# A decoder layer: context turned by VectorE in 32x32 blocks instead of by TensorE

## The diff under test

The context is fetched twice. Once, at a later step than before, as rows into `Cx`, for the addition alone. And once by column quarters: four transfers for each chunk, each of which puts 64 columns of all tokens on 32 partitions (`cq`, token within its block of 32 on the partition). One VectorE instruction then turns all 32x32 blocks of the chunk into `cT`. TensorE's `turn_context` and ScalarE's `put_context` are gone. Feature order within `cT` becomes even and odd features instead of lower and upper half, and the weights' slices follow it. Four key products are named for division between two half steps; the set has three entries, (0,0), (0,1) and (1,1).

```diff
-CTX_AT = {0: (12, 0), 1: (13, 0), 2: (20, 1), 3: (27, 1)}
+CTX_AT = {0: (11, 1), 1: (13, 0), 2: (20, 1), 3: (27, 1)}
-CTX_LOAD_AT = {0: 4, 1: 10, 2: 16, 3: 21}
-CTX1_AGAIN_AT = 20
+CTX_LOAD_AT = {0: 15, 1: 19, 2: 20, 3: 21}
+CTX_SPREAD_AT = {0: 10, 1: 11, 2: 16, 3: 16}
-           "context": {0}, "u": {(0, 0), (0, 1)}, "out": {(0, 1)}}
+           "keys": {(0, 0), (0, 1), (1, 1)}, "u": {(0, 0), (0, 1)}, "out": {(0, 1)}}
-        Cx1 = at(201728, "Cx1", [P, CB, D])
+        cq = [at(o, f"cq{c}", [P, CB * CB, D // CB]) for c, o in enumerate((205824, 201728, 205824, 189440))]
 # TensorE
-Wraw[:, 1, e, k * P:(k + 1) * P], Wraw[:, 0, e, :]      (the same for M with Wraw[:, 2, ...])
+Wraw[:, 1, e, k:D:KT], Wraw[:, 0, e, :]
-            def turn_context(c, bank, halves=(0, 1)):
...
-                for j in range(2 * halves[0], 2 * (halves[-1] + 1)):
-                    for k in range(KT):
-                        lo = (j % 2 * KT + k) * P
-                        r = t.transpose(ps[:, bank + j // 2, lo:lo + P], context_of(c)[:, j, k * P:(k + 1) * P], ident[:, :])
-                    if j % 2:
-                        r.then_inc(ctx_turned, 1)
+            def project_keys(c, e, bank, halves=(0, 1)):
+                t.wait_ge(cT_put, c + 1)
...
+                if (c, e) in DIVIDED["keys"]:
+                    for half in halves:
+                        cols = slice(2 * half * P, 2 * (half + 1) * P)
+                        for k in range(KT):
+                            r = t.matmul(ps[:, bank, cols], A_T[:, k, e * P:(e + 1) * P], cT[c % 2][:, k, cols],
+                                         start=(k == 0), stop=(k == KT - 1))
+                    if 1 in halves:
+                        r.then_inc(keys_made, 1)
+                    return
 # VectorE, at the places of CTX_AT, ahead of its other work there
+            def turn_context(c):
+                v.wait_ge(ctx_spread[c % 2], 16 * CB * (c // 2 + 1))
...
+                v.transpose(cT[c % 2][:, :, :].rearrange("p k (m t) -> p k m t", t=32),
+                            cq[c][:, :, :].rearrange("p m (i k) -> p k m i", k=KT)).then_inc(cT_put, 1)
 # ScalarE
-            def put_context(c, bank):
...
 # SyncE queue
+            def spread_context(c):
+                for r in range(CB):
+                    q.dma_start(cq[c][32 * r:32 * (r + 1), :, :],
+                                ctx_1024[c * CB:(c + 1) * CB, :, 64 * r:64 * (r + 1)].rearrange(
+                                    "b (m t) c -> t (b m) c", t=32)).then_inc(ctx_spread[c % 2], 16)
```

More of the change, by code:

```diff
@@ L296, in decoder_layer @@
         ctx_in = [sem(f"ctx_in{c}") for c in range(NC)]
-        ctx1_in = sem("ctx1_in")
+        ctx_spread = [sem(f"ctx_spread{p}") for p in range(2)]
         Wqk_loaded, Wv_loaded = sem("Wqk_loaded"), sem("Wv_loaded")
@@ L320, in decoder_layer @@
             sem(n) for n in ("o_clipped", "o_squared", "o_summed", "bp_added", "o_normed", "o_made"))
-        ctx_turned, cT_put, keys_made, kT_put, vals_made, u_put = (
-            sem(n) for n in ("ctx_turned", "cT_put", "keys_made", "kT_put", "vals_made", "u_put"))
+        cT_put, keys_made, kT_put, vals_made, u_put = (
+            sem(n) for n in ("cT_put", "keys_made", "kT_put", "vals_made", "u_put"))
         x_added, ctx_added, s_made, nm_made, p_exped, p_turned, pT_put = (
@@ L382, in down_bank @@
             return 2 + j if c == NC - 1 else 2 + j % 2
-        def context_of(c):
-            return Cx1[:, :, :] if c == 1 else rows(Cx, c)
         def parts(place, here, divided):
@@ L541, in multiply_a @@
                     for e in range(KT):
-                        r = t.matmul(ps[:, A_IN, k * D:(k + 1) * D], Wraw[:, 1, e, k * P:(k + 1) * P], Wraw[:, 0, e, :],
+                        r = t.matmul(ps[:, A_IN, k * D:(k + 1) * D], Wraw[:, 1, e, k:D:KT], Wraw[:, 0, e, :],
                                      start=(e == 0), stop=(e == KT - 1))
@@ L564, in multiply_m @@
                 for e in range(KT):
-                    r = t.matmul(ps[:, M_IN, half * D:(half + 1) * D], Wraw[:, 2, e, half * P:(half + 1) * P], WfT[:, e, :],
+                    r = t.matmul(ps[:, M_IN, half * D:(half + 1) * D], Wraw[:, 2, e, half:D:KT], WfT[:, e, :],
                                  start=(e == 0), stop=(e == KT - 1))
@@ L568, in multiply_m @@
                     r.then_inc(m_made, 1)
-            def turn_context(c, bank, halves=(0, 1)):
-                t.wait_ge(ctx_in[c], 16)
-                if c == 0 and 0 in halves:
+            def project_keys(c, e, bank, halves=(0, 1)):
+                t.wait_ge(cT_put, c + 1)
+                if (c, e) == (0, 0):
+                    t.wait_ge(a_put, 1)
                     t.wait_ge(rests, 16)
-                if c == 0 and 1 in halves:
+                if (c, e) == (0, 1):
                     t.wait_ge(vt_put, 6)
-                if c == 1:
+                if (c, e) == (1, 0):
                     t.wait_ge(kT_put, 1)
-                if c == 2:
+                if (c, e) in ((1, 1), (2, 0)):
                     t.wait_ge(norm.put, 10)
-                if c == 3:
-                    t.wait_ge(u_put, 4)
-                for j in range(2 * halves[0], 2 * (halves[-1] + 1)):
-                    for k in range(KT):
-                        lo = (j % 2 * KT + k) * P
-                        r = t.transpose(ps[:, bank + j // 2, lo:lo + P], context_of(c)[:, j, k * P:(k + 1) * P], ident[:, :])
-                    if j % 2:
-                        r.then_inc(ctx_turned, 1)
[L589 to L596, removed]
                 if (c, e) == (2, 1):
@@ L606, in project_values @@
             def project_values(c, i, bank, halves=(0, 1)):
-                t.wait_ge(cT_put, 2 * (c + 1))
+                t.wait_ge(cT_put, c + 1)
                 if c == 0 and i == 0:
@@ L677, in between @@
                         multiply_m(half)
-                for c, place in CTX_AT.items():
-                    for halves in parts(place, (s, a), c in DIVIDED["context"]):
-                        turn_context(c, 6, halves)
                 for c, places in KEYS_AT.items():
                     for e in range(KT):
-                        if (s, a) == places[e]:
-                            project_keys(c, e, KEYS_IN[c][e])
+                        for halves in parts(places[e], (s, a), (c, e) in DIVIDED["keys"]):
+                            project_keys(c, e, KEYS_IN[c][e], halves)
                 for c, places in U_AT.items():
@@ L698, in between @@
                         if c == 1:
-                            t.wait_ge(cT_put, 8)
+                            t.wait_ge(u_put, 4)
                         turn(norm, NC + c, 6, xn)
@@ L1116, in between @@
                     subtract_first(3, REST_AT.index((s, a)))
+                for c, place in CTX_AT.items():
+                    if (s, a) == place:
+                        turn_context(c)
                 if (s, a) == (STEPS - 1, 1):
@@ L1167, in turn_x3 @@
                             xq[c - 1][:, :, :].rearrange("p m (i k) -> p k m i", k=KT)).then_inc(x3_put, 1)
+            def turn_context(c):
+                v.wait_ge(ctx_spread[c % 2], 16 * CB * (c // 2 + 1))
+                if c == 0:
+                    v.wait_ge(v_made, 6)
+                if c == 1:
+                    v.wait_ge(qk_made, 4 * NC)
+                if c >= 2:
+                    v.wait_ge(vals_made, 2 * (c - 1))
+                v.transpose(cT[c % 2][:, :, :].rearrange("p k (m t) -> p k m t", t=32),
+                            cq[c][:, :, :].rearrange("p m (i k) -> p k m i", k=KT)).then_inc(cT_put, 1)
             def put_logits(n, chunks):
@@ L1558, in between @@
                     put_weights(M_T, M_IN, m_made, m_put_)
-                for c, place in CTX_AT.items():
-                    if (s, a_) == place:
-                        put_context(c, 6)
                 for c, places in KEYS_AT.items():
@@ L1792, in add_context @@
                     g.wait_ge(norm.normed, CB * NC + b + CB)
-                if b == CB:
-                    g.wait_ge(ctx1_in, 16)
+                    g.wait_ge(ctx_in[b // CB], 16)
                 g.tensor_tensor(X[:, b, :], X[:, b, :], Cx[:, b, :], ALU.add).then_inc(ctx_added, 1)
@@ L1952, in fetch_context @@
             def fetch_context(c):
-                q.dma_start(context_of(c), rows(cv, c)).then_inc(ctx_in[c], 16)
+                q.dma_start(rows(Cx, c), rows(cv, c)).then_inc(ctx_in[c], 16)
+            def spread_context(c):
[3 more added lines that the diff above has]
+                                    "b (m t) c -> t (b m) c", t=32)).then_inc(ctx_spread[c % 2], 16)
             def spread_x3(c):
@@ L2029, in sync_program @@
                 for c in range(NC):
-                    if s == CTX_LOAD_AT[c]:
-                        if c == 1:
+                    if s == CTX_SPREAD_AT[c]:
+                        if c == 0:
                             q.wait_ge(a_made, 1)
@@ L2034, in sync_program @@
```

(9 more changed lines are left out.)

## The computation

```python
def layer(x, ctx):                      # x, ctx: (16, 128, 256)
    x = x + diff_attention(layernorm(x))      # 16 heads, two softmaxes each
    x = x + cross_attention(layernorm(x), ctx, ctx)
    x = x + moe_ffn(layernorm(x))             # shared SwiGLU + 16 experts, top 2
    return x

def cross_attention(q, k, v):           # k = v = ctx
    qp, kp, vp = q @ Wq.T + bq, k @ Wk.T + bk, v @ Wv.T + bv
    attn = softmax((qp / 8.0) @ kp.T)
    return gelu((attn @ vp) @ Wf.T + bf) + v
```

## The kernel as it stood

| | before |
|---|---|
| time, median of 3 | 533.02 us |
| profiled execution: its time, its span | 535.37 us, 534.1 us |
| TensorE matmul busy | 512.5 us (96%) |
| VectorE busy | 329.1 us (62%) |
| ScalarE busy | 241.8 us (45%) |
| GpSimd busy | 220.1 us (41%) |
| chain that ended last | TensorE 70%, VectorE 14%, issue 5%, the SyncE queue 4%, ScalarE 3%, DMA 2% |
| mean granted TensorE clock | 0.993 of full speed |

### Its profile

How to read it: one execution, slowest core, us unless ns; L and a number is a source line. 1 busy time by engine, 2 the same in 40 slices (tenths; PEclk the granted TensorE clock), 3 DMA queues, 4 the chain that set the end, 5 groups by cost and what they waited for, 6 DMA issues and landing times.

```text
span 534.1 us, 10603 instructions
## 1 busy us (share of the span) xinstructions
PE 512.5 (96%) x3706; PEld 356.5 (67%) x3706; DVE 329.1 (62%) x717; ACT 241.8 (45%) x376; POOL 220.1 (41%) x428
## 2 busy tenths in 40 slices
PE   8988899999999999999899999998999999999998
PEld 7554455445655657655574476466999999999557
DVE  6878887899998996995443752212444444443285
ACT  8346665666656657545304100101655555554110
POOL 2445787677545645503020044662233333333200
PEclk9999998999999999999899999999999999999999
DMA  7894373555341409983079516224643434331472
GB/s 236 246 239 151 114 220 98 174 145 161 112 143 34 162 13 112 275 202 95 11 251 348 188 43 215 89 84 86 110 101 100 102 98 105 95 99 51 144 288 80
DMA packets 92612, 75.05 MB, mean 141 GB/s; under 512 B 49968, under 2 KB 85936, under 8 KB 90768
## 3 DMA queue, kind: packets, MB, share of 16 engines
q1 hardware_dynamic: 88576, 63.19, 45.1%
q0 software_dynamic: 3792, 10.39, 5.3%
q10 hardware_dynamic: 192, 0.79, 0.7%
HBM read 46.87 MB, written 27.08 MB: 138 GB/s over the span
## 4 chain that ended last, share of the span: by engine, by line
PE 70%; DVE 14%; issue 5%; SPq 4%; ACT 3%; DMA 2%; POOL 1%; DVEq 0%; POOLq 0%; ACTq 0%
PE ps L747 17%; PE ps L808 16%; PE ps L760 10%; PE ps L819 8%; PE ps L522 3%; DVE nmax L1002 2%; PE ps L453 2%; SPq L1941 2%; PE ps L510 2%; PE ps L649 2%; PE ps L624 2%; PE ps L489 2%; DVE OT L1009 2%; SPq L1949 1%; DMA pack_q<-qk_parts 1%
## 5 line engine op out<-in xcount | busy, mean ns | idle before, releaser
L808 PEld LDWEIGHTS ps<-xt,Wn 128*128 128x128 f32 x752 | 91.0, 192 | 4.9 <-issue 2.6
L808 PE MATMUL ps<-xt,Wn 128*128 128x128 f32 x752 | 91.5, 275 | 1.7 <-DVE xt L1270 1.6
L1002 DVE TENSOR_REDUCE nmax<-ps 128x8 f32<-128x1024 f32 x64 | 77.4, 1214 | 17.3 <-PE ps L489 16.4
L1786 POOL DMA_INDIRECT y_rows<-yo,goes_to x47 | 45.7, 972 | 77.2 <-DVE yo L1286 76.8
L1507 ACT ACTIVATE prob<-ps 128x1024 f32<-128x1024 f32 x64 | 65.3, 1021 | 26.7 <-PE ps L510 26.5
L1604 ACT ACTIVATE sil<-ps 128x512 f32<-128x512 f32 x32 | 19.1, 597 | 115.9 <-PE ps L747 115.8
L1278 DVE TENSOR_TENSOR ht<-sa,ps 128x256 f32<-128x256 f32 x47 | 19.7, 420 | 73.5 <-PE ps L819 70.1
L747 PE MATMUL ps<-xT,W2s 128*128 128x512 f32 x128 | 60.4, 594 | 0.2 <-DVE hTs L1201 0.2
L747 PE MATMUL ps<-xT,W1s 128*128 128x512 f32 x124 | 58.7, 595 | 0.7 <-ACT sil L1604 0.6
L760 PE MATMUL ps<-W3s,hTs 128*128 128x256 f32 x256 | 56.5, 381 | 0.0
L1891 POOL DMA_INDIRECT x_slots<-XN,slot_i x32 | 31.8, 993 | 58.6 <-DVE slot_i L1251 38.0
(11 more groups left out here) (193 smaller groups left out, 790.9 us busy)
## 6 DMA issues: line engine op xcount, KB each, us to landing
W<-in_L_ffn_routed_w_dram SPq DMA_DIRECT2D x16, 512.0 KB, 8.9
pack_q<-qk_parts SPq DMA_DIRECT2D x48, 128.0 KB, 3.2
xg<-x_slots SPq DMA_DIRECT2D x92, 64.0 KB, 2.2
x_slots<-zero SPq DMA_DIRECT2D x11, 512.0 KB, 11.6
qk_parts<-part SPq DMA_DIRECT2D x21, 256.0 KB, 3.0
pack_k<-qk_parts SPq DMA_DIRECT2D x42, 128.0 KB, 3.1
W<-in_L_ffn_routed_w_dram SPq DMA_DIRECT2D x4, 1024.0 KB, 9.1
yg<-y_rows SPq DMA_DIRECT2D x4, 1024.0 KB, 8.8
```

What stands on the lines that cost most here:

```text
L808: r = t.matmul(ps[:, 2 + p, h * P:(h + 1) * P], Wn[:, n % 3, k, h * P:(h + 1) * P], xt[:, p, k, :], start=(k == 0), stop=(k == KT - 1))
L1002: v.tensor_reduce(nmax[:, s % 4, a, :, :], ps[:, b:b + 2, :].rearrange("p m (h t) -> p m h t", h=4), AX_X, ALU.max, negate=True).then_inc( ...
L1786: g.indirect_dma_start(out=y_rows, out_offset=bass.IndirectOffsetOnAxis(ap=goes_to[:, n:n + 1].bitcast(U32), axis=0), in_=yo[:, p, :], in_ ...
```

## A guess before measuring

TensorE and VectorE, both almost without pause in the first attention, were taken to bound by whichever is last at each place; +2.0 + 0.9 - 0.9 = +2.0 us, +1.8 after absorption, gave 534.8 us, range 531.0 to 538.0.

## Measured

Run time went up by 2.2%.

| | before | after |
|---|---|---|
| time, median | 533.78 us (4 runs, 532.75 to 535.92) | 546.01 us (4 runs, 544.67 to 547.43) |
| ratio, 95% interval | | 1.0225, 1.019 to 1.026 |
| span of the profiled execution | 534.1 us | 543.4 us |
| TensorE matmul busy | 512.5 us | 511.5 us |
| VectorE busy | 329.1 us | 332.6 us |

The change costs 12.2 us. The page of the kernel after shows new ones: its chain now runs over TensorE for 56% of the span and over DMA for 12%. Of those 12%, 9 are the scatter of the expert routing behind the loop, so the loop's own share has to be read by stretches.

The account below looks back on a forecast made before the run.

Parts of the forecast that it names:

- The fetches need nothing counted: Quarter fetches, issued four for one ahead of others on the same queue: data needed a step or more later, nothing counted.
- Contexts 0 and 1, +2.0 us of VectorE's delay: Turns near 100 and 110 us, VectorE having 0.3 us free in 10: some 2.0 of their 2.5 us delay.
- Context 2, -0.9 us: Turn where the chain of waits runs over TensorE, alone full from 147 to 152 us: 0.9 us gained.
- Context 3, +0.9 us: Turn just ahead of VectorE's normalization on the chain at 183.9 us: adds up to 1.2 us, counted as 0.9.
- The turn's own price, 1.24 us: Each of four 128x1024 turns added to VectorE in the first attention takes 1.24 us, 5.0 us in all.
- The sum: Over the first attention's 32 steps: +2.0 + 0.9 - 0.9 = +2.0 us, a little absorbed by evener half steps, leaving +1.8.

## Looking back

### Why the prediction was wrong

The main cause is the SyncE queue. The sixteen fetches of context quarters were issued on a queue that was nearly full already: from 118 to 141 us of the kernel before it was issuing for 3.4 to 4.4 us of each step of about 4.6 us. They stood ahead of stores of row maxima and came too late for VectorE. With all sixteen left out and the four turns of VectorE kept, the kernel took 537.65 us beside 533.67 us for the kernel before, a ratio of 1.0083 in place of 1.0225. So the fetches are 1.4 of the 2.25%, and the turns with the rest of the change 0.8.

The other way round, twelve of the fetches added to the kernel before, with their data used by nothing, cost 5.7 us (540.82 beside 535.13 us), and still 7.2 us when each moved 4 KB in place of 128 KB (540.83 beside 533.67 us; the ratios, 1.0130 and 1.0122, agree). Added to the 4.0 us of the run without fetches, that comes near the 12.2 us of the whole, but it is in part luck, as the losses do not fall at the same places. Here and below, the loss at a step of the loop is how much later VectorE's turn of the attention output starts there than in the kernel before, counted from step 10. The kernel after lost 5.0 us at step 11, where the added fetches lost nothing, and 4.0 us at steps 18 and 19, where they lost 6.1 us, or 4.8 us with 4 KB each.

- **"The fetches need nothing counted": this step failed.** The prediction said that they are issued four for one but needed a step or more later. It looked neither at how full the queue was nor at what stood behind them. The step between their places in the tables was no step in time: of context 0's four fetches the first was issued at 99.1 us and the last at about 100.9 us, and VectorE wanted them at 99.8, so VectorE was idle for 4.5 us and TensorE for 4.7 us. Eight fetches in a row held the queue for 4.06 us, and TensorE waited 2.6 us for the row maxima behind them. With context 0 fetched two steps earlier, in step 8, the loss at step 11 fell from 5.0 to 0.4 us. With context 3 fetched in step 23 in place of step 16, so that four fetches and not eight stand in a row, the 4.0 us lost at steps 18 and 19 vanished.
- **Contexts 0 and 1, +2.0 us of VectorE's delay.** The prediction counted this since VectorE was almost full there. With all fetches left out, the loop lost 1.3 us by step 14 and, after a stretch at 0.72 of the clock, 3.0 us by step 15. The mechanism was right, VectorE was the engine that ended last there: the chain of waits of that run lies on it from 96 to 117.7 us, and it was busy for 4.86 us of the 5 from 112 us on. The term left out the clock: TensorE had been busy for 3.47 of those 5 us, and in the next three the granted clock was 0.72.
- **Context 2, -0.9 us: this step failed too.** The prediction counted a gain, since TensorE was the full engine there. But the row of the chain with TensorE's transposes was taken for the place of the turn after the change, and VectorE was nearly as full there as TensorE (4.54 and 5.00 of 5 us). With the turn moved, it stood on the chain for 1.23 us, and 1.1 us were lost at step 20, of which 0.7 came back by step 22. The run without fetches shows the same, 1.2 us lost at step 20 and 0.8 back. No gain from TensorE's lost transposes is seen at this place.
- **Context 3, +0.9 us.** Right in direction: 0.7 us were lost at step 27.
- **The turn's own price, 1.24 us,** was read from the same instruction on the same shape and was 1.23 us in the kernel after.
- **The sum.** The prediction was +1.8 us with nothing for the fetches; with the fetches left out the rest measured 4.0 us (537.65 beside 533.67 us). The direction was right, but by a smaller cause than the one that made most of the loss, and the forecast 534.8 us (range 531.0 to 538.0) would have missed the 546.0 us even with this part exact.

The Trainium skill says in "DMA: Bandwidth & Descriptors", section "Issuing engines are not separate DMA queues", that issuing from several engines only saves the sequencer's time for starting a transfer, which is usually small beside the transfer. The traces agree for one transfer: about 0.5 us of issuing beside 3.3 us to landing. They differ in what follows for this kernel: from 131.86 to 140.37 us the queue issued 13 transfers and had almost no pause, so hardly any time was left to issue in, and the loss that stays when each added fetch moves only 4 KB shows that this counts. Moving the fetches to another engine's queue was not tried.

A lower granted clock is seen in every run with such a wait. In the kernel after, the four products of context with `A_T` behind the 4.7 us pause took 2.07 us and the next four 1.15. With the twelve fetches added to the kernel before, the granted clock was 0.50 from 140 to 145 us, behind a wait of 4.1 us. The Trainium skill describes this in "TensorE: Matmul & The Clock Gate", section "Part 1: The HAM clock gate": the array gets half of its pulses when it has lately not been busy. The granted clock of 0.70 from 101 to 106 us, and of 0.50 in the two microseconds after, agrees.

What stays open: how the division of three key products and the later row fetches count by themselves, which were not run alone. With context 0 fetched in step 8 and context 3 in step 23, all fetches kept, the ratio was 1.0100, and without any fetch 1.0083. The intervals overlap, so what the late fetch of context 1 costs is not shown.

### What to carry to other kernels

Before transfers are added, add up what their queue already issues in a step (here 0.5 to 0.9 us each, and no less for the small ones), and ask which small and urgent transfer stands behind them. Splitting one transfer into four cost more here than the 3.5 us of TensorE's work that it saved. When two engines are both over 90% busy, count moved work first as a cost on the receiver, as context 2 shows, and add the time that the matmuls behind each new pause take at the lower clock.

### What the runs showed that had not been expected

- The issuing of a transfer took as long for 4 KB as for 128 KB: eight took 5.22 and 5.34 us. Only the landing differs, 2.3 and 4.1 us in the median.
- Making room at one place of a full queue moves the wait: with context 0's fetches in step 8, context 1's turn waited 2.2 us, and in that trace, the slowest of four executions, 1.7 of the 4.6 us won at step 11 were left at the end of the loop. The timed ratio fell by 0.9%, some 4.7 us.
- The clock fell without a long stop of TensorE. With the turns and no fetches TensorE was busy for 3.47 of 5 us with no wait over 1.22 us, and the granted clock was 0.72 in the three microseconds after; eight products took 3.24 us in place of 1.92.
